# Cross attention begins inside the end of self attention; the masked tiles come third and fourth; row numbers stand ahead of the subtraction, and the scatters are split by the root

**Profiler page.** The page is one execution under the profiler, slowest core; times in us unless marked ns, Lnnn a source line. Parts: engine busy times, 40 slices in busy tenths (PEclk is TensorE's granted clock), DMA queues, the critical chain, the costliest instruction groups (busy, mean ns, idle before and its releaser), DMA issues.

```text
span 613.6 us, 14392 instructions
## 1 busy us (share of the span) xinstructions
PE 538.0 (88%) x4028; PEld 502.6 (82%) x4028; DVE 410.3 (67%) x912; ACT 332.4 (54%) x669; POOL 277.7 (45%) x251
## 2 busy tenths in 40 slices
PE   5999999999779998998648999999999999999600
PEld 4988988889668887887437999999999999999600
DVE  2636656665456775776345988788888888888336
ACT  2433333333235553555135787777977787878404
POOL 5550000000012665656440456666567667676733
PEclk9999999999979998998656999999999999999955
DMA  8799999900000321322169899999999999998377
GB/s 270 269 386 384 386 385 385 358 0 1 0 1 13 109 89 67 114 93 101 68 207 337 229 256 264 267 242 245 260 269 272 254 268 261 256 260 218 46 196 239
DMA packets 91833, 127.69 MB, mean 208 GB/s; under 512 B 6736, under 2 KB 62992, under 8 KB 91808
## 3 DMA queue, kind: packets, MB, share of 16 engines
q1 hardware_dynamic: 76320, 107.22, 52.7%
q0 software_dynamic: 14592, 19.93, 16.2%
q10 hardware_dynamic: 896, 0.23, 0.2%
HBM read 62.58 MB, written 64.78 MB: 208 GB/s over the span
## 4 chain that ended last, share of the span: by engine, by line
PE 73%; issue 7%; DMA 6%; DVE 6%; ACT 4%; another core or an unknown queue 2%; POOL 1%; SPq 1%; ACTq 0%; DVEq 0%; POOLq 0%
PE ps L347 17%; PE ps L349 16%; PE ps L348 16%; PE ps L857 4%; DMA expert_sum<-yb,home_row 3%; PE ps L787 2%; PE ps L820 2%; PE ps L965 2%; PE ps L849 2%; PE ps L841 2%; PE ps L901 2%; PE ps L905 1%; PE ps L908 1%; DMA xg<-expert_rows 1%
## 5 line engine op out<-in xcount | busy, mean ns | idle before, releaser
L612 POOL DMA_INDIRECT expert_sum<-yb,home_row x80 | 161.6, 2020 | 108.2 <-DVE home_row L1524 77.2
L347 PE MATMUL ps<-gT_h,w_h 128*128 128x256 f32 x320 | 94.8, 296 | 1.8 <-issue 1.3
L347 PE MATMUL ps<-w_h,h_h 128*128 128x256 f32 x320 | 91.0, 284 | 1.4 <-DVE h_l L1517 1.4
L349 PE MATMUL ps<-gT_h,w_l 128*128 128x256 f32 x320 | 91.8, 287 | 0.0
L348 PE MATMUL ps<-gT_l,w_h 128*128 128x256 f32 x320 | 91.6, 286 | 0.0
L348 PE MATMUL ps<-w_l,h_h 128*128 128x256 f32 x320 | 90.5, 283 | 0.0
L349 PE MATMUL ps<-w_h,h_l 128*128 128x256 f32 x320 | 90.5, 283 | 0.0
L568 POOL DMA_INDIRECT expert_rows<-x_all,idx x64 | 63.2, 987 | 30.7 <-issue 19.2
L1517 DVE TENSOR_TENSOR h_l<-hf,h_h 128x1024 fp32r<-128x1024 f32 x40 | 49.0, 1225 | 30.8 <-ACT h_h L1179 25.0
L1172 ACT ACTIVATE hf<-ps,b1s 128x256 f32<-128x256 f32 x160 | 63.0, 484 | 7.4 <-PE ps L349 7.1
L347 PEld LDWEIGHTS ps<-gT_h,w_h 128*128 128x128 f32 x320 | 62.4, 195 | 2.4 <-issue 1.5
(11 more groups left out here) (246 smaller groups left out, 1310.9 us busy)
## 6 DMA issues: line engine op xcount, KB each, us to landing
expert_rows<-zeros SPq DMA_DIRECT2D x32, 1152.0 KB, 14.2
w1f<-in_L_ffn_w SPq DMA_DIRECT2D x40, 512.0 KB
w2f<-in_L_ffn_w SPq DMA_DIRECT2D x40, 512.0 KB
xg<-expert_rows SPq DMA_DIRECT2D x40, 288.0 KB
total<-expert_sum SPq DMA_DIRECT2D x16, 256.0 KB, 5.4
x_all<-in_x SPq DMA_DIRECT2D x8, 256.0 KB, 7.4
expert_sum<-x_all SPq DMA_DIRECT2D x8, 256.0 KB
expert_sum<-total SPq DMA_DIRECT2D x4, 512.0 KB
```

Of the source, the lines that this page charges most:

```text
L347: pe.matmul(o, ah, bh, start=first, stop=False)
L349: return pe.matmul(o, al, bh, start=False, stop=last)
L612: pool.indirect_dma_start(out=sums[p], out_offset=bass.IndirectOffsetOnAxis(ap=home_row[:, p, c:c + 1], axis=0), in_=yb[:, p, c], in_offse ...
```

**Starting point.**

| | us |
|---|---|
| median of 3 runs | 617.08 |
| lowest, highest | 616.58, 620.49 |
| the profiled execution | 615.4 |
| its span, first to last instruction | 613.6 |

**Reference program.**

```python
x = _layernorm(x + _L0_attn_ref(x, ...))                       # self attention, 2 x 1024 rows of 256
x = _layernorm(x + _L0_xattn_ref(x, ctx_1024, ctx_1024, ...))  # cross attention
x = _layernorm(x + _L0_ffn_ref(x, ...))                        # 16 experts, 4 a row

# _L0_xattn_ref: 16 heads of 16, 64 keys
scores = jnp.einsum('bhqd,bhkd->bhqk', Q, K) / jnp.sqrt(jnp.float32(D_K))
scores = jnp.where(pad == 0, NEG, scores)
causal = jnp.tril(jnp.ones((Sq, Sk), dtype=bool))
scores = jnp.where(causal, scores, NEG)
probs = jax.nn.softmax(scores, axis=-1)
out = jnp.einsum('bhqk,bhkd->bhqd', probs, V)

# _L0_ffn_ref: the router
logits = hidden_states @ router_w + router_b
topw, topi = jax.lax.top_k(jax.nn.softmax(logits, axis=-1), 4)
```

**Change tried.** It has five parts.

- Order of the tiles: `tile_of(k)` swaps row blocks 0 and 1, so that the first two tiles in time need no mask and the third and fourth are the masked ones. `first_scores`, the copy for the mask, becomes a stage of its own ahead of the routing of an earlier tile.
- The first steps of cross attention move into the last steps of self attention: on TensorE the queries of the first two tiles and the scores of both, on ScalarE their copies and the first exponentials, on VectorE the first maximum and subtraction. In exchange the last tile's `norm1`, `turn_x1` and its copy move back into the first steps of cross attention.
- VectorE's list: `rows_of` to `indices` and the shares stand behind `head_max` and ahead of `sub_max`; the statistics `stats2`, `aggr2`, `var2` come last, not in between; `head_norm` stands ahead of `logits_out`.
- POOL's list: two scatters, the root of the next tile, two scatters in every step (before: root, four scatters, and the split only in the last two steps).
- Eight first steps of cross attention are written out (before six), and the last steps have lists of their own (`ending`), in which TensorE's `cturn_p` stands ahead of `turn_o`. ScalarE's `x1_again` goes ahead of `cexps`.

The diff, cut to its core:

```diff
+def tile_of(k):
+    return 1 - k if isinstance(k, int) and k < 2 else k
+def is_causal(t):
+    return isinstance(t, int) and B <= t < 2 * B
+def query_bank(t):
+    return 6 if isinstance(t, int) and t < 2 else 4
...
-            steady = [(1, causal), (3, root2), (4, dispatch)]
-            ending = [(4, dispatch_first), (3, root2), (4, dispatch_rest)]
-                for skew, fn in steady if t < NT + 2 else ending:
+                for skew, fn in ((1, causal), (4, dispatch_first), (3, root2), (4, dispatch_rest)):
...
             def cquery(t, p, k):
-                if not (isinstance(t, int) and t == 0):
+                if not (isinstance(t, int) and t < 2):
                     cquery_of(t, p, k)
+                if isinstance(t, int) and t == 2:
+                    turn_x1(NT - 1, (NT - 1) % 2, (NT - 1) // 2)
...
+            def last_scores(t, p, k):
+                scores(t, p, k)
                 if isinstance(t, int) and t == NT - 1:
                     cquery_of(0, 0, 0)
+            def last_turn_x1(t, p, k):
+                if isinstance(t, int) and t == NT - 2:
+                    cscores_of(1, 1, 0)
+                if not (isinstance(t, int) and t == NT - 1):
+                    turn_x1(t, p, k)
+                if isinstance(t, int) and t == NT - 3:
+                    cquery_of(1, 1, 0)
                     cscores_of(0, 0, 0)
-                turn_x1(t, p, k)
...
             pipeline(pe, NT, [(1, cscores), (3, turn_o), (2, cturn_p), (4, positions), (3, project), (2, cattend_first),
-                              (0, cquery), (2, cattend_rest)])
+                              (0, cquery), (2, cattend_rest)],
+                     ending=[(2, cturn_p), (3, turn_o), (4, positions), (3, project), (2, cattend_first), (2, cattend_rest)], unrolled=UNROLLED)
...
+            def last_finish(t, p, k):
+                if isinstance(t, int) and t == NT - 1:
+                    head_max_of(0, 0, 0)
+                    sub_max_of(0, 0, 0)
+                finish(t, p, k)
...
-            pipeline(dve, NT, [(3, head_inv), (4, logits_out), (3, head_norm), (4, largest), (4, norm2), (4, without_top), (4, chosen_mask),
-                               (1, head_max), (1, sub_max), (4, rows_of), (4, next_rows), (3, stats2), (4, chosen_rows),
-                               (3, aggr2), (4, slots), (3, var2), (4, indices), (4, share_sum), (4, all_shares)])
+            order = [(3, head_inv), (3, head_norm), (4, logits_out), (4, largest), (4, norm2), (4, without_top), (4, chosen_mask),
+                     (1, head_max), (4, rows_of), (4, next_rows), (4, chosen_rows), (4, share_sum), (4, slots), (4, all_shares),
+                     (4, indices), (1, sub_max), (3, stats2), (3, aggr2), (3, var2)]
```

More of the change, by code:

```diff
@@ L48 @@
 RAMP = 4
+UNROLLED = 8
 BIAS = 2
@@ L64, in upto, with pipeline @@
     return min(t + ahead, NT - 1) if isinstance(t, int) else t + ahead
+def query_bank(t):
+    return 6 if isinstance(t, int) and t < 2 else 4
 def score_bank(t, p):
     return 4 if isinstance(t, int) and t == 0 else 2 * p
-def pipeline(eng, n, stages, ramp=None, ramp_steps=0):
+def pipeline(eng, n, stages, ramp=None, ramp_steps=0, ending=None, unrolled=0):
     depth = max(skew for skew, _ in stages)
-    first = depth + depth % 2 + 2
+    first = max(depth + depth % 2 + 2, unrolled)
     pairs = (n - first) // 2
     def static(t):
-        for skew, fn in ramp if t < ramp_steps else stages:
+        for skew, fn in ramp if t < ramp_steps else ending if ending and t > n else stages:
             if 0 <= t - skew < n:
@@ L576, in ready @@
                 pool.sem_inc(passed, 1)
[L578 to L581, removed]
             def dispatch_first(t, p, k):
@@ L812, in cquery @@
             def cquery(t, p, k):
[L813 removed]
+                if not (isinstance(t, int) and t < 2):
                     cquery_of(t, p, k)
+                if isinstance(t, int) and t == 2:
+                    turn_x1(NT - 1, (NT - 1) % 2, (NT - 1) // 2)
             def cquery_of(t, p, k):
                 pe.wait_ge(cqc, freed(t) + 1)
+                bank = query_bank(t)
                 for oc in range(KD):
                     for ic in range(KD):
[L820 to L821 removed]
+                        mm = pe.matmul(ps[:, bank, oc * P:(oc + 1) * P], wqT[:, ic, oc * P:(oc + 1) * P],
+                                       x1T[:, ic, ds(p * S + tile_of(k) * P, P)], start=ic == 0, stop=ic == KD - 1)
                 mm.then_inc(cq_ps, 1)
             def cscores(t, p, k):
[L825 removed]
+                if not (isinstance(t, int) and t < 2):
                     cscores_of(t, p, k)
@@ L830, in cscores_of @@
                 pe.wait_ge(cqc, done(t))
-                if isinstance(t, int) and 0 < t <= B:
-                    pe.wait_ge(first_ok, t)
+                if isinstance(t, int) and is_causal(t - 1):
+                    pe.wait_ge(first_ok, t - B)
                 else:
@@ L898, in project @@
                 pe.wait_ge(coca, done(t))
+                if isinstance(t, int) and t == 0:
+                    pe.wait_ge(x1c, done(NT - 1))
                 pe.wait_ge(x2, freed(t) + 1)
@@ L1066, in q_out @@
             def q_out(t, p, k):
-                if not (isinstance(t, int) and t == 0):
+                if not (isinstance(t, int) and t < 2):
                     q_copy(t, p, k)
+                if isinstance(t, int) and t == 2:
+                    x1_turned(NT - 1, (NT - 1) % 2, (NT - 1) // 2)
             def q_copy(t, p, k):
@@ L1095, in cexps, with cexps_of @@
             def cexps(t, p, k):
+                if not (isinstance(t, int) and t == 0):
+                    cexps_of(t, p, k)
+            def cexps_of(t, p, k):
                 act.wait_ge(csub, done(t))
@@ L1346, in sub_max, with early_norm1 @@
                                   hmax[:, p].unsqueeze(2).broadcast_to([P, HEADS, SK]), ALU.subtract).then_inc(csub, 1)
+            def last_finish(t, p, k):
+                if isinstance(t, int) and t == NT - 1:
+                    head_max_of(0, 0, 0)
+                    sub_max_of(0, 0, 0)
+                finish(t, p, k)
+            def early_norm1(t, p, k):
+                if not (isinstance(t, int) and t == NT - 1):
+                    norm1(t, p, k)
+            pipeline(dve, NT, [(3, last_finish), (2, p_low), (3, early_norm1), (1, row_max), (0, q_low)])
             pv = ps[:, 5, 0:PAIRS * 2 * VW].rearrange("p (h c) -> p h c", c=VW)
```

67 lines of the change are left out of this document (44 added, 23 removed).

**Predicted.** The prediction took mostly TensorE as the bound, with hand-offs between engines at cross attention's start and end. Terms -9.7 - 2 - 4.3 = -16 from 617.1 gave 601.1 us; range 597 to 609, 598 to 606 from the terms' ends.

**After the run.** Change in run time: -1.9%.

The changed kernel takes **604.41 us**, median of ten runs (602.96 to 606.55), against 616.04 of the kernel before in the same series: ratio **0.981**, 95% interval 0.978 to 0.984. The forecast was 601.1 us, with a range of 597 to 609. The profiled execution took 603.62 us with a span of 601.8, against 615.4 and 613.6.

What follows compares the result with a forecast made beforehand.

Steps and rivals of the forecast that it cites:

- The start: Beginning of cross attention, up to lg of tile 1: moving first steps into self attention saves 9.7 us.
- the fourth tile's step: Masked step at the start: TensorE waits about 1.4 us for tile 0's mk, next scores at 186.0.
- POOL's mask beside VectorE: Masked tiles at the start: mask (1.17) overlaps VectorE's work on another tile, costing 0 to 1.2 us each, taken as 0.
- The 8.5: Gain at the start instead of 9.7 us if VectorE's mk and POOL's mask exclude each other.
- The steady steps: Tile 1 to tile 13: steps of 7.33 us, 12 of them saving 2 us, between -4 and +1.
- the wait for the positions (0.69 in the ending) hides under the maximum: Steady steps: VectorE's wait for the positions adds nothing to the 7.33 us step.
- the ring: Steady cycle through VectorE and POOL: idx, two scatters, next tile's root, lg, mk, maximum, pos, idx; 7.33 us.
- POOL becomes the pace: Rival for the steady steps: the wait for positions does not hide, steps take 8.0, total 607.7 us; chance 0.17.
- The end: Tile 13 to tile 15: two steps take 14.5 us instead of 19.45, saving 4.3, between 3.6 and 4.9.
- up to 1.3 more: Last two steps: extra us beyond 14.5 if TensorE runs at 1.2 GHz.
- clock rival: TensorE's clock falls: at the start 605.8 us, chance 0.12; or in the steady steps 628 us, chance 0.05.

Runs made afterwards that it cites:

- e2: The changed kernel with ScalarE's two copies to oT put ahead of the router's lmax, lexp and top; 597.67 us, ratio 0.977 to the kernel before.
- e1: The changed kernel with one scatter instead of two ahead of the next tile's root, except in the last three tiles; 604.69 us, ratio 0.989.
- e3: The changed kernel with its new start, but VectorE's and POOL's old orders from the sixth step and no ending lists; 602.90 us, ratio 0.985.
- e5: The changed kernel with one scatter ahead of the root (except last three tiles) and copies to oT ahead of the router's three; 603.09 us, ratio 0.977.
- e8: The kernel before with ScalarE's copies to oT ahead of the router's three; 615.38 us, ratio 0.997.
- e10: The kernel before with its cross attention steps written out, with no loop; 612.71 us, ratio 1.003.
- e9: The changed kernel with one scatter ahead of the root (except last three tiles), copies to oT ahead, and steps written out without loop; 597.97 us, ratio 0.979.
- e4: The kernel before with only the new orders, scatters split by the root in every step, and the ending lists; 615.01 us, ratio 1.006.
- e11: The changed kernel with all its cross attention steps written out, with no loop; 601.20 us, ratio 0.984.
- e12: The changed kernel with copies to oT ahead of the router's three and all cross attention steps written out, no loop; 596.79 us, ratio 0.977.
- e7: The kernel before, unaltered, run again for a second trace; 618.5 us in one run.

**Why the prediction was right or wrong.**

**The start: right in its path and its size**, -9.46 for -9.7 (the forecast's own 187.0 and 196.62 give -9.6). One link was wrong: in the fourth tile's step TensorE waited last for `oT`, done 0.35 behind `mk`, and not for `mk`. That is the step that failed in the middle, already here, where the next scores were still on time (185.77 for 186.0). POOL's mask beside VectorE was taken at 0 of 0 to 1.2. The first mask ran beside nothing, as VectorE stood until it was done:

```profile
174.37 1.22 DVE L1383 TENSOR_REDUCE hmax<-prob 128x16 f32<-128x1024 f32 x1 [1.40 <-POOL prob L576]
```

It cost nothing, as TensorE had work until the next scores, which were on time at 176.87. The second mask runs 179.70 to 180.85, and `mk` (180.67, 0.20 long, elsewhere 0.17 or 0.18) lies across its end:

```profile
179.70 1.15 POOL L576 TENSOR_SCALAR_AFFINE_SELECT prob<-prob 128x1024 f32<-128x1024 f32 x1 [1.36 <-DVE prob L1372]
```

```profile
180.67 0.20 DVE L1460 TENSOR_TENSOR mk<-rest,lg 128x16 fp32r<-128x16 f32 x1
```

So the overlap cost 0.03 at most. The Trainium skill (SBUF — State Buffer, section "Who interferes with whom") has such a pair exclude each other; here only the last 0.18 of the mask lay beside `mk`, and as the profile's spans on POOL are rough, the rows do not decide whether `mk` started inside the mask. The 8.5 that the prediction worked out from the rule did not come, but so short an overlap does not test the rule.

**The steady steps: here a step failed**, "the wait for the positions (0.69 in the ending) hides under the maximum". It does not, in 8 of 12 steps, by 0.4 to 0.7. The ring was walked through VectorE and POOL with their queues and through TensorE's matmul, but not through ScalarE, whose copies to `oT` TensorE needs ahead of the positions and which the unchanged list keeps behind work that waits for `lg`. With that list turned round (e2) the ring is 7.29, as worked out (7.33). So the size of the term was +0.73 instead of -2 by this order. The rival "POOL becomes the pace" had the mechanism and half of its price: 7.69, between 7.33 and 8.0. The argument against it, that a maximum stands between, was wrong: the maximum is there, but the wait is longer.

The middle for before was a chance as well: 91.60 and 95.93 in two traces. Between tiles 1 and 13 the kernels that the ring does not pace had steps of over 8.6 in most traces (before twice, e1, e3, e5, e8, e10; not e9), those paced by the ring with two scatters ahead in none (changed twice, e2, e4, e11, e12). On the chips where before has them the new order so saves more than the first two traces show; that the ring prevents them is a correlation of these traces and not tried by itself. The same two groups differ in POOL's list as well: behind the root it issues four scatters in a row (before, e3, e8, e10) or three (e1, e5, e9) in the first, and two in the second. No run separates the two.

**The end: right mechanism, size -3.35 for -4.3**, and -4.2 in the second execution. (The second trace of before has 18.09 here instead of 19.45, so from trace to trace the gain lies between 2.0 and 4.2.) So 0.84 of the missing 0.95 is what two executions of the same kernel differ by, and between them stands TensorE's clock in the last tile's values (3.47 against 2.13), which the forecast had named as up to 1.3 more.

**The clock** held at 1.00 through the start and the middle, so neither clock rival came. TensorE was idle 8.7 of 92.33 us there, some 0.7 a step. The Trainium skill (TensorE: Matmul & The Clock Gate, section "What's actually happening") calls the throttled state the default that activity lifts; the trace agrees in so far as the grant fell behind TensorE's stand in e7, and shows no fall with the waits of this middle.

**The sum.** Of the 3.3 us between 601.1 and 604.41, the middle's 2.7 and the end's 0.95 are more than all; the median of before was 1.0 lower in the longer series than in the three runs from which the forecast started. 604.41 lies in the forecast's own 598 to 606, but as far from 601.1 as from the rival's 607.7. So the time alone does not tell the two apart; the traces do, and they speak for the rival's mechanism.

**What to carry to other kernels.**

When an order is turned so that a ring through two engines becomes the pace, walk the ring through every engine that one of its links waits for, and look at what stands ahead of that link's input in the queue of an engine that the change leaves alone. A wait seen in another stage with a price (0.69 here) hides only if its source has not moved as well. And before a ring is shortened, work out who is next: with the root earlier, a chain through TensorE and ScalarE became the pace and nothing was gained, while the small edit on ScalarE gave the step that the forecast had worked out (7.29 for 7.33).

**What the runs showed of the hardware.**

- In three traces VectorE stood in one step for a release that the trace cannot name, and ScalarE and TensorE stood for a part of it: 2.72 us (before), 2.93 (e3), 5.33 (e7). Behind it the granted clock was 0.50, from 237.2 to 240.6, from 210.6 to 217.4 and from 266.8 to 273.6. e10 has such stretches of half clock as well (from 270.0 to 280.2), so it is not the loop. What it is stays open.
- With the steps written out, a step was 0.2 to 0.3 us shorter (e12 against e2, e11 against the changed kernel), but e10, e11 and e12 took 1.2 to 1.5 us more from the last `lg` to the experts than the same kernels with the loop (17.59, 17.90 and 18.02 against 16.35, 16.62 and 16.50). e9 lost its time later.
- The kernel before took 611 us on three chips and 617.8 on a fourth, and there its runs lay 10 us apart (611.69 to 621.77).
